# Split float32 products on TensorE: the pass with the low part of the data moved to third place, with a wait of its own

### What is the reference?

```python
def _L0_ffn_ref(...):                      # runs twice; 16 experts of 64, shared 352
    shared = silu(x @ shared_w_gate.T) * (x @ shared_w_up.T) @ shared_w_down.T
    shared = shared * sigmoid(x @ shared_gate_w.T)
    ...                                    # softmax, top 2 of 16 -> combine
    gu = jnp.einsum('nd,edf->nef', x, w_gate_up)
    g, h = jnp.split(gu, 2, axis=-1)
    h = jax.nn.silu(g) * h
    return jnp.einsum('nef,efd,ne->nd', h, w_down, combine) + shared

def _L1_ffn_ref(...):                      # runs twice; 8 experts of 512, top 2
    ...                                    # router -> comb
    for e in range(E):
        he = gelu(xf @ W1[e].T + b1[e], approximate=False)
        ye = he @ W2[e].T + b2[e]
        out = out + comb[:, e:e + 1] * ye
```

### What was edited?

`three` now runs high times high, low weights times high data, and high weights times low data, in that order, and can wait in front of the last. `down0`, `down` and the first `up` of a tile wait for the high part in front of the first pass and for the low part in front of the third.

```diff
-            def three(dst, w_hi, w_lo, x_hi, x_lo, start, stop):
+            def three(dst, w_hi, w_lo, x_hi, x_lo, start, stop, low=None):
                 MM(dst, w_hi, x_hi, start=start, stop=False)
-                MM(dst, w_hi, x_lo, start=False, stop=False)
-                return MM(dst, w_lo, x_hi, start=False, stop=stop)
+                MM(dst, w_lo, x_hi, start=False, stop=False)
+                if low:
+                    pe.wait_ge(*low)
+                return MM(dst, w_hi, x_lo, start=False, stop=stop)
...
-                pe.wait_ge(s_ul, r * N0 + k + 1)
+                pe.wait_ge(s_uh, r * N0 + k + 1)
                 three(Y0[:], down_w(w0h, k), down_w(w0l, k), hi[0:M, n, :], lo[0:M, n, :],
-                      k == 0, k == N0 - 1).then_inc(s_dn, 1)
+                      k == 0, k == N0 - 1, (s_ul, r * N0 + k + 1)).then_inc(s_dn, 1)
...
-                        pe.wait_ge(m_xl, t + 1)
+                        pe.wait_ge(m_xh, t + 1)
...
-                          xh[:, t % 2, :], xl[:, t % 2, :], True, True).then_inc(m_up, 1)
+                          xh[:, t % 2, :], xl[:, t % 2, :], True, True, (m_xl, t + 1) if c == 0 else None).then_inc(m_up, 1)
...
-                    pe.wait_ge(m_lo, n + 1)
+                    if c in HI_BY_ACT:
+                        pe.wait_ge(m_hiA, t * len(HI_BY_ACT) + HI_BY_ACT.index(c) + 1)
+                    else:
+                        pe.wait_ge(m_hiD, t * (CH1 - len(HI_BY_ACT)) + c // 2 + 1)
...
-                                 hi[:, n % RING, :], lo[:, n % RING, :], c == 0, c == CH1 - 1)
+                                 hi[:, n % RING, :], lo[:, n % RING, :], c == 0, c == CH1 - 1, (m_lo, n + 1))
```

### What does the profiler show before the change?

One profiled execution on the slowest core, in us unless ns is written; L12 is line 12 of the kernel. 1 busy time (PEld: TensorE's weight loads), 2 busy tenths in 40 slices (PEclk: granted clock), 3 DMA queues, 4 the chain that ended last, 5 costly groups with the idle time before them and its releaser, 6 DMA issues.

```text
span 1204.1 us, 17008 instructions
## 1 busy us (share of the span) xinstructions
PE 1002.4 (83%) x4796; PEld 790.9 (66%) x4796; DVE 822.2 (68%) x2552; ACT 649.0 (54%) x1287; POOL 636.9 (53%) x599
## 2 busy tenths in 40 slices
PE   5999999989889999997664699995578863999980
PEld 3878888767668788885443577774356652777770
DVE  6777777756777777775454476774588844677774
ACT  4656565677645555563110467674466711766763
POOL 2565666633336566664677156565116763556661
PEclk8999999999999999998555799998699955999995
DMA  9960000000000000000112576662301116666637
GB/s 334 413 248 1 0 0 0 1 1 1 1 1 1 1 0 0 0 1 0 37 50 94 199 244 232 243 222 64 101 21 35 44 39 212 207 232 238 232 109 222
DMA packets 44918, 122.79 MB, mean 102 GB/s; under 512 B 8240, under 2 KB 21168, under 8 KB 38960
## 3 DMA queue, kind: packets, MB, share of 16 engines
q1 hardware_dynamic: 34864, 101.24, 23.4%
q0 software_dynamic: 9984, 20.73, 5.5%
HBM read 31.25 MB, written 42.27 MB: 61 GB/s over the span
## 4 chain that ended last, share of the span: by engine, by line
PE 39%; POOL 18%; DVE 13%; issue 13%; DMA 9%; ACT 7%; POOLq 0%; DVEq 0%; SPq 0%; ACTq 0%
PE bank L797 8%; PE bank L798 8%; PE bank L799 8%; DMA y_rows<-ysb,to_row 7%; POOL slot_rows L495 6%; POOL y_rows L515 5%; POOL lo L464 5%; PE bank L803 4%; PE bank L860 2%; DVE lo L1754 2%; PE bank L1043 1%; DMA y_pairs<-y_rows 1%; DVE work L1468 1%; ACT work L670 1%; PE bank L1147 1%
## 5 line engine op out<-in xcount | busy, mean ns | idle before, releaser
L464 POOL TENSOR_TENSOR lo<-work,hi 128x512 fp32r<-128x512 f32 (+1 forms) x176 | 227.3, 1292 | 176.7 <-ACT hi L597 176.6
L515 POOL DMA_INDIRECT y_rows<-ysb,to_row x184 | 186.2, 1012 | 159.0 <-DVE ysb L1723 115.1
L597 ACT ACTIVATE hi<-work 128x512 fp32r<-128x512 f32 (+1 forms) x176 | 111.0, 631 | 101.3 <-DVE work L1419 100.8
L495 POOL DMA_INDIRECT slot_rows<-row,pos x128 | 124.9, 976 | 61.1 <-issue 34.4
L1409 DVE TENSOR_TENSOR work<-work,bank 128x512 f32<-128x512 f32 (+1 forms) x176 | 120.5, 684 | 53.2 <-ACT work L603 46.8
L797 PE MATMUL bank<-xh,w_high 128*128 128x512 f32 (+1 forms) x352 | 142.0, 403 | 2.0 <-ACT work L603 1.3
L1754 DVE TENSOR_TENSOR lo<-work,hi 128x512 fp32r<-128x512 f32 x184 | 126.7, 691 | 21.3 <-ACT hi L672 18.1
L799 PE MATMUL bank<-xh,w_low 128*128 128x512 f32 (+1 forms) x352 | 139.5, 396 | 0.0
L798 PE MATMUL bank<-xl,w_high 128*128 128x512 f32 (+1 forms) x352 | 139.4, 396 | 0.0
L670 ACT ACTIVATE work<-bank,staged 128x512 f32<-128x512 f32 x184 | 129.6, 706 | 8.4 <-PE bank L799 8.1
L1419 DVE TENSOR_TENSOR work<-work,bank 128x512 f32<-128x512 f32 (+1 forms) x176 | 120.4, 684 | 12.8 <-DVE work L1409 2.1
(11 more groups left out here) (223 smaller groups left out, 2319.6 us busy)
## 6 DMA issues: line engine op xcount, KB each, us to landing
staged<-experts SPq DMA_DIRECT2D x46, 1028.0 KB, 5.0
slot_rows<-row SPq DMA_DIRECT2D x1, 19008.0 KB, 51.2
xg<-slot_rows SPq DMA_DIRECT2D x46, 264.0 KB, 4.1
y_pairs<-y_rows SPq DMA_DIRECT2D x16, 512.0 KB, 5.1
experts_raw<-w_all SPq DMA_DIRECT2D x2, 2048.0 KB, 14.0
y_rows<-ysb,to_row POOLq DMA_INDIRECT x184
w_raw<-w_all SPq DMA_DIRECT2D x4, 520.0 KB, 7.0
slot_rows<-row,pos POOLq DMA_INDIRECT x128, 2.3
```

Of the source, the lines that this page charges most:

```text
L464: nc.gpsimd.tensor_tensor(lo[0:M, n, :], work[0:M, 1, n, :], hi[0:M, n, :].bitcast(F32), ALU.subtract).then_inc(s_ul, 1)
L495: nc.gpsimd.indirect_dma_start(to, bass.IndirectOffsetOnAxis(pos[:, q % ROW_RING, j, k:k + 1], 0), row[:, q % ROW_RING, j, :], None).then_ ...
L515: nc.gpsimd.indirect_dma_start(y_rows[:], bass.IndirectOffsetOnAxis(to_row[:, t % 4, b:b + 1], 0), ysb[:, t % 2, b, :], None).then_inc(m_s ...
L597: A(hi[0:M, n, :], work[0:M, 1, n, :], ACT.Copy).then_inc(s_uh, 1)
```

### How long did it take before?

| | us |
|---|---|
| median of 3 runs | 1209.75 (1205.34 to 1210.65) |
| the profiled execution's own time | 1205.89 |
| its span, first to last instruction | 1204.1 |
| PE busy (matmul) | 1002.4, 83% |
| PE weight loads | 790.9, 66% |
| VectorE busy | 822.2, 68% |
| ScalarE busy | 649.0, 54% |
| GpSimd busy | 636.9, 53% |

### Did it help?

The kernel now needs 1.0% less time.

The changed kernel took 1194.89 us (median of 5 runs, 1193.55 to 1198.57) beside 1206.97 us for the kernel before (median of 5; three of them gave the 1209.75 us of the table above): 12.1 us less, ratio 0.990, 95% interval 0.9879 to 0.9921.

The account below looks back on a forecast made before the run. PE was taken to bound the kernel where the change acts. Two thirds of 13.7 us of waits, 9 us, plus about 1 us at routed-layer starts, off 1209.75 us gave about 1200 us, between 1192 and 1208.

Parts of the forecast that it names:

- PE's waiting goes straight into the time: First feed-forward layer and routed experts: PE sets the pace, matmuls filling 59.91 and 58.51 of 60 us, so its waits cost time.
- A wait shrinks by at most the two passes that run in front of it: PE's 36 low-part waits: short ones vanish, long ones lose 0.46 us; 0.38 us each, 13.7 us at most, 9 us counted.
- the forecast's reserve: Only two thirds of 13.7 us, 9 us, counted: the high part comes shortly before the low, so PE meets later chunks sooner.
- The same for the waits on VectorE's low part: PE's 18 weight-load waits for VectorE's low part, 13.3 us together, mean 0.74 us: 0.38 us saved each at most.
- About 1 us at the starts of the routed layers: Starts of the two routed layers: about 1 us saved, added to the 9 us from shorter waits.
- The way to a slower kernel: Wait inside a product holds back the next weight load: 400 passes x 0.11 us = 44 us, about 1244 us; slower 0.06.

### Why was the prediction right?

The forecast was 1200 us, 10 us less, with a range of 1192 to 1208; measured were 1194.89 us, 12.1 us less. The main cause: PE sets the pace in both kinds of expert layers, and with the wait moved behind two passes that need only the high part it loses less there. In the profiled executions the two first feed-forward layers fell from 424.7 to 419.4 us and the two routed layers from 312.9 to 309.9 us. That makes 8.3 us of the 10 us forecast; 3.7 us more came from stages that the change does not touch, so it is partly luck that the total came out so close.

*PE's waiting goes straight into the time.* Right. With the new order of passes and every wait in front as before, the kernel took 1206.59 us beside 1208.10, no difference that can be measured; with the wait moved in the first layers alone it took 1200.25, in the routed experts alone 1201.93. It is the place of the wait, not the order.

*A wait shrinks by at most the two passes that run in front of it, 0.46 us; 0.38 us each was taken, and two thirds of the sum, 9 us.* Right in sum. In the first layers it held almost as told: PE's waits for GpSimd's low part went from 18 and 10.5 us to 5 and 3.3 us, and the layers lost 5.3 us, where two thirds of 18 x 0.38 are 4.6. Twelve short waits of 0.43 to 0.48 us went whole; the four long ones, 4.0 us together, came to 3.1 us, in keeping with the forecast's reserve that a PE that runs sooner meets the next late chunk sooner. What is read off the weight loads overstates such a wait: one of 0.46 us was worth 0.30 us in the starts of the passes.

*The same for the waits on VectorE's low part.* In size between a third of the forecast and all of it, wrong in mechanism. Moving the wait in the routed experts alone made those layers 6.0 us shorter, and in the two profiles of the full change it was 3.0 and 5.3 us, against 4.6 us forecast and 1 us for the starts. About 1.6 us of each are the starts (below), so the waits themselves gave 4.4, 1.4 and 3.7 us where 4.6 were forecast. PE's waits there did not shrink by 0.38 us each: they read 13.3 us before and 13.1 and 11.9 us after. The forecast put these waits down to single late chunks and took a third off in case PE met the next late chunk sooner. The runs show one cause for them: a ring of four buffers for the numbers of the result rows (`to_row`) makes VectorE stand, tile by tile, for a scatter that GpSimd issued for an earlier tile. When PE ran ahead, VectorE came to that point sooner and stood longer, 42.9 us instead of 31.3, and its low parts came late again. With the ring made eight deep PE's wait for VectorE is gone whether the wait is moved or not: the kernel before then took 1195.38 us beside 1207.72, with 302.5 us in the routed layers; with the change as well these took 300.1 us. The Trainium skill, "Perfetto Trace Analysis", section "Optimization Strategy", says that a gap which repeats on the engine that should be saturated can mean too little buffer space, or too few buffers, for the next tile. The trace agrees: PE, the engine that sets the pace here, stood 17 times for VectorE's low part, and that went with the deeper ring. The ring itself was one engine further back: VectorE stood for it 28 times in 46 tiles.

*About 1 us at the starts of the routed layers.* Right in kind, too low: 1.6 us. The first up product of a layer now starts with the high part of the gathered rows alone. The timelines of the kernel before, and of the changed one:

```profile
669.86 1.11 PE L803 MATMUL bank<-small_sb,xg 128*128 128x128 f32 x4 [17.01 <-DMA xg<-slot_rows]
...
672.55 0.76 PE L797 MATMUL bank<-xh,staged 128*128 128x512 f32 x1 [1.57 <-DVE xl L1716]
```

```profile
662.99 1.12 PE L805 MATMUL bank<-small_sb,xg 128*128 128x128 f32 x4 [17.00 <-DMA xg<-slot_rows]
...
664.89 0.77 PE L797 MATMUL bank<-xh,staged 128*128 128x512 f32 x1 [0.78 <-ACT xh L651]
...
665.59 0.29 PEld L801 LDWEIGHTS bank<-xl,staged 128*128 128x128 f32 x1 [0.23 <-DVE xl L1721]
```

2.69 us from the transposes to the first pass became 1.90: 0.8 us in this layer, and 0.8 us in the second as well (2.69 to 1.89). The short wait that is left stands in front of the third pass.

*The way to a slower kernel, a restart of 0.11 us at each wait inside a product.* It did not happen: where the low part is there in time, the passes of a product follow by 0.22 to 0.23 us, also across the wait, and the first layers got faster.

*What the forecast did not have.* The changed stages are 8.3 us shorter in the profiled pair, of 12.0 us between the spans. 2.1 us of the rest are the attention between the two first layers, 106.1 and then 104.0 us: at its start PE's granted clock fell in the kernel before, and not in the changed one. Windows of the two (the last three numbers are the granted clock, the DMA engines' busy share and GB/s):

```profile
252.00:256.00 4.00, 4.00 (x19) 2.82 (x18) 0.69 (x1) 1.71 (x4) 0.00 (x0) 0.67 0.01 4
```

```profile
252.00:256.00 4.00, 3.40 (x29) 3.08 (x27) 2.90 (x9) 3.68 (x18) 0.91 (x1) 1.00 0.00 0
```

A granted clock of 0.67 is a mean of the two levels, 2.4 and 1.2 GHz, over that stretch. PE had stood for 1.98 us for VectorE (`work`) until 250.38 in the kernel before, and for 1.99 us until 248.29 in the changed one, so the pause alone does not tell the two apart. Over all the kernels of the experiments, the drop was there in the four profiles with the wait of the first layers in its old place, and in one of the four with it moved. So the change does not take it away for good; whether it makes it rarer stays open (all the untouched stages together took 462.8 to 469.0 us with that wait moved, 466.5 to 471.6 without).

The last 1.6 us are a sum of other untouched stages. The second attention alone, between the two routed layers, went from 185.3 to 183.2 us; the others together grew by 0.5 us. Windows over the second attention, of the kernel before, then of the changed kernel in its first profile and in its second:

```profile
826.00:1011.00 185.00, 113.43 (x593) 84.12 (x591) 116.84 (x557) 79.31 (x179) 88.92 (x90) 0.78 0.19 63
```

```profile
818.00:1001.00 183.00, 110.96 (x592) 82.06 (x590) 116.50 (x557) 79.20 (x179) 88.77 (x90) 0.80 0.20 64
814.00:999.00 185.00, 113.52 (x589) 83.96 (x587) 116.21 (x557) 79.36 (x179) 88.51 (x90) 0.78 0.19 63
```

The changed kernel took 183.2 us there at a mean granted clock of 0.80 and 185.4 us at 0.78, the clock of the kernel before. So these 2.1 us are not shown to come from the change.

### What carries over to other kernels?

Where a sum of several passes waits for operands that come at different times, put the passes whose operands come first in front, and give the last operand a wait of its own, just ahead of the pass that reads it; it cost nothing here where it was already met. Before counting the saving, follow the late operand back through its producer: if that stands for a ring or a transfer, the wait comes back, and a deeper ring may be worth more. In the routed layers the deeper ring alone saved 10.4 us, the moved wait alone or in the full change 3.0 to 6.0. Read such gains by stage: over the eight profiles the untouched stages came to 462.8 to 471.6 us together, a spread nearly as large as the gain.

### What did the runs show of the hardware?

The scatter of 512 rows landed late. In one tile of the kernel before GpSimd issued its four parts in 0.96 to 1.12 us each with about 0.30 us between them; VectorE, which waits for the landing, went on 5.07 us after the end of the last issue (720.67 to 725.74), in a stretch where the transfers kept the DMA engines 0.68 busy. It is the longest such time in that layer; where VectorE stood for over 1 us it was 4.29 to 5.07 us. No run here shows whether the other transfers made it so long. The Trainium skill, "Perfetto Trace Analysis", section "Per-instruction lifecycle: what the profiler-reported window actually captures", says that the row of a DMA instruction does not hold the movement of the data. The trace agrees: 0.96 us in the row, five more until the waiting engine moved.
